# Moving weight splits out of the half tile, and output weights out of the opening of the last attention

**Profile.** The page is one execution under the profiler, slowest core; times in us unless marked ns, Lnnn a source line. Parts: engine busy times, 40 slices in busy tenths (PEclk is TensorE's granted clock), DMA queues, the critical chain, the costliest instruction groups (busy, mean ns, idle before and its releaser), DMA issues.

```text
span 2171.5 us, 28876 instructions
## 1 busy us (share of the span) xinstructions
PE 2130.3 (98%) x10334; PEld 1785.0 (82%) x10334; DVE 1024.7 (47%) x1716; ACT 919.5 (42%) x1366; POOL 939.5 (43%) x812
## 2 busy tenths in 40 slices
PE   8999999999999999999999999999999899999996
PEld 7888888888888888888888888888888788888884
DVE  7888885423233244332222222222222234989887
ACT  5444544422223232244444544444444553455452
POOL 3322144300000022246566575665655941368685
PEclk9999999999999999999999999999999999999998
DMA  7132244212020123434344353453443651322312
GB/s 247 50 94 97 69 143 147 79 68 78 0 77 27 50 78 40 111 117 146 112 143 144 105 159 102 146 159 101 150 127 117 204 193 55 121 64 65 125 44 78
DMA packets 116094, 229.64 MB, mean 106 GB/s; under 512 B 36872, under 2 KB 37913, under 8 KB 115740
## 3 DMA queue, kind: packets, MB, share of 16 engines
q1 hardware_dynamic: 106828, 201.79, 30.5%
q0 software_dynamic: 9184, 26.76, 3.6%
HBM read 187.59 MB, written 40.93 MB: 105 GB/s over the span
## 4 chain that ended last, share of the span: by engine, by line
PE 84%; DVE 5%; POOL 5%; issue 3%; DMA 1%; ACT 1%; SPq 0%; POOLq 0%; DVEq 0%; ACTq 0%
PE bank L117 15%; PE bank L118 15%; PE bank L119 15%; PE pair L118 12%; PE pair L117 12%; PE pair L119 12%; PE bank L1168 2%; PE pair L1833 1%; POOL ml_w L1469 1%; POOL a_prob L470 1%; PE bank L1029 1%; DVE a_mass L811 1%; POOL a_normed L511 1%; POOL a_normed L508 1%; DMA x_tiles<-x 1%
## 5 line engine op out<-in xcount | busy, mean ns | idle before, releaser
L1477 DVE TENSOR_TENSOR ml_h<-pair,ml_h 128x512 fp32r<-128x512 f32 (+1 forms) x272 | 183.7, 675 | 916.2 <-ACT pair L1632 915.8
L1632 ACT ACTIVATE ml_h<-pair,ml_b 128x512 fp32r<-128x512 f32 (+1 forms) x272 | 184.1, 677 | 836.6 <-PE pair L119 828.2
L1469 POOL TENSOR_TENSOR ml_w<-ml_stage,ml_w 128x1024 fp32r<-128x1024 f32 x176 | 422.9, 2403 | 0.0
L117 PE MATMUL bank<-ml_w,ml_h 128*128 128x512 f32 x1056 | 415.7, 394 | 3.6 <-DVE ml_h L1477 3.6
L117 PE MATMUL pair<-xt,ml_w 128*128 128x512 f32 (+1 forms) x1088 | 416.5, 383 | 0.0
L119 PE MATMUL pair<-xt,ml_w 128*128 128x512 f32 (+1 forms) x1088 | 416.5, 383 | 0.0
L118 PE MATMUL pair<-xt,ml_w 128*128 128x512 f32 (+1 forms) x1088 | 416.5, 383 | 0.0
L118 PE MATMUL bank<-ml_w,ml_h 128*128 128x512 f32 x1056 | 411.6, 390 | 0.0
L119 PE MATMUL bank<-ml_w,ml_h 128*128 128x512 f32 x1056 | 411.5, 390 | 0.0
L117 PEld LDWEIGHTS pair<-xt,ml_w 128*128 128x128 f32 x1088 | 204.6, 188 | 40.6
L118 PEld LDWEIGHTS pair<-xt,ml_w 128*128 128x128 f32 x1088 | 204.5, 188 | 40.1
(11 more groups left out here) (207 smaller groups left out, 3329.8 us busy)
## 6 DMA issues: line engine op xcount, KB each, us to landing
ml_stage<-w_all SPq DMA_DIRECT2D x176, 512.5 KB, 3.6
x_tiles<-x SPq DMA_DIRECT2D x23, 1024.0 KB, 7.6
a_res<-x SPq DMA_DIRECT2D x16, 1024.0 KB, 7.8
ml_other<-w_all SPq DMA_DIRECT2D x32, 256.5 KB, 5.9
ml_res<-x SPq DMA_DIRECT2D x8, 1024.0 KB, 5.6
x<-a_res SPq DMA_DIRECT2D x7, 1024.0 KB, 4.4
x1s<-ml_res SPq DMA_DIRECT2D x7, 1024.0 KB, 4.3
out<-a_res SPq DMA_DIRECT2D x7, 1024.0 KB, 4.5
```

What stands on the lines that cost most here:

```text
L117: pe.matmul(out, w[0], x[1], start=start, stop=False)
L1469: pool.tensor_tensor(w[:, 1], stage[:, ring, 0:2 * D], w[:, 0].bitcast(F32), ALU.subtract).then_inc(w_ready, 1)
L1477: dve.tensor_tensor(h_hl[:, j % 2, 1, 0:n], hid_bank[j % 2][:, 0:n], h_hl[:, j % 2, 0, 0:n].bitcast(F32), ALU.subtract).then_inc(hid_ready, 1)
L1632: last = act.activation(dst, hid_bank[j % 2][:, 0:n], ACT.Relu, bias=b1[:, j:j + 1])
```

**Starting point.**

| | before |
|---|---|
| median of 3 runs | 2173.97 us (2172.16 to 2175.35) |
| profiled execution: its own time | 2173.63 us |
| profiled execution: span | 2171.5 us |
| TensorE busy | 2130.3 us (98%) |
| VectorE busy | 1024.7 us (47%) |
| ScalarE busy | 919.5 us (42%) |
| GpSimd busy | 939.5 us (43%) |
| granted clock of TensorE, mean | 0.995 |

**Reference program.**

```
x = x + tanh(g_xattn[0]) * L0_xattn(layernorm(x), ctx)        # 16 heads, 64 keys, causal mask
x = x + tanh(g_ffn[0])   * L0_ffn(layernorm(x))               # relu(x@sw1+sb1)@sw2+sb2, and one of two experts by argmax
x = x + tanh(g_xattn[1]) * L1_xattn(layernorm(x), ctx)        # biases on q, k, v and the output
x = x + tanh(g_ffn[1])   * L1_ffn                             # only layernorm(y)*ln_g + ln_b of y is seen here, after the attention's sum
x: (4, 1024, 512) float32, context: (4, 64, 512)
```

**Patch.** In the half tile, pieces are split five ahead in place of eight, so that 13 and not 16 splits stand in it, and none in its first three iterations; the late tile splits two pieces in each of its first three iterations to come back to eight ahead. The half tile's residual rows are gathered by GpSimd in iteration 8 in place of 6, and their lists are loaded within the half tile, no longer in the late tile. The late tile's places are permuted so that the output weights' room is free after piece 13; ScalarE makes their high half in the late tile's last iteration, GpSimd their low half at the start of the last attention, and VectorE no longer makes it. VectorE scales the three rows (output bias, gain, bias of the last norm) inside the first attention step, after its second transposes, in place of before the step. The context and key weights are loaded two pieces earlier.

```diff
--- before.py
+++ after.py
@@ -186,8 +186,9 @@
     c_in, c_split, c_ready, k_split, k_ready, v_in, v_split, v_ready, valued, k_stored, v_stored = (
         sem(name + n) for n in ("c_in", "c_split", "c_ready", "k_split", "k_ready", "v_in", "v_split", "v_ready",
                                 "valued", "k_stored", "v_stored"))
+    wo_ready = sem(name + "wo_ready")
     if not final:
-        wo_ready, wq_ready = sem(name + "wo_ready"), sem(name + "wq_ready")
+        wq_ready = sem(name + "wq_ready")
     k_in = [sem(f"{name}k_in{n}") for n in range(2)]
     x_first = [sem(f"{name}x_first{n}") for n in range(SUB)]
     (cleared, small_in, w_hi, w_ready, k_loaded, v_loaded, stored, normed_x, norm_chain, rstd_done, norm_ready, full,
@@ -354,10 +355,10 @@
 
     def early_sync(sp, j, piece_done, before):
 
-        if j == 11:
+        if j == 9:
             load_context(sp)
             load_biases(sp)
-        if j == 13:
+        if j == 11:
             sp.wait_ge(piece_done, before + 1)
             load_keys_weight(sp)
 
@@ -527,11 +528,18 @@
             if j >= 14:
                 normalise(0, 0, j - 14)
 
+        def low_output_weights():
+            pool.wait_ge(w_hi, 2)
+            for h in range(2):
+                ks = slice(2 * h, 2 * h + 2)
+                pool.tensor_tensor(wo_hl[:, 1, ks], wo_raw[:, ks], wo_hl[:, 0, ks].bitcast(F32),
+                                   ALU.subtract).then_inc(wo_ready, 1)
+
         def opening():
             if final:
                 for i in (2, 3):
                     normalise(0, 0, i)
-                pool.wait_ge(rows_done, 3)
+                low_output_weights()
             else:
                 clear_keys(pool)
                 clear_values(pool)
@@ -543,11 +551,7 @@
                 norm_terms(1)
                 for i in range(SUB):
                     normalise(0, 0, i)
-                pool.wait_ge(w_hi, 2)
-                for h in range(2):
-                    ks = slice(2 * h, 2 * h + 2)
-                    pool.tensor_tensor(wo_hl[:, 1, ks], wo_raw[:, ks], wo_hl[:, 0, ks].bitcast(F32),
-                                       ALU.subtract).then_inc(wo_ready, 1)
+                low_output_weights()
 
         def step(s):
             if final and s.has_last:
@@ -555,6 +559,8 @@
             if s.has_w:
                 norm_terms(s.u + 2)
             if final:
+                if isinstance(s.u, int) and s.u == 0:
+                    pool.wait_ge(rows_done, 3)
                 pool.wait_ge(res_loaded[s.par], 16 * (s.pair + 1))
                 pool.tensor_tensor(res[:, s.par], res[:, s.par],
                                    rows[:, 0, :].unsqueeze(1).to_broadcast([P, SUB, D]),
@@ -608,8 +614,8 @@
         dve.tensor_tensor(wv_hl[:, 1, k], wv_raw[:, k], wv_hl[:, 0, k].bitcast(F32),
                           ALU.subtract).then_inc(v_ready, 1)
 
-    def early_scalar(act, j):
-        scalar(act, piece=j)
+    def early_scalar(act, j, piece_done, before):
+        scalar(act, piece=(j, piece_done, before))
 
     def early_vector(dve, j):
         vector(dve, piece=j)
@@ -677,7 +683,7 @@
                     ins = act.activation(xt_0[:, 0, a], open_bank(kind, a), ACT.Copy)
                 ins.then_inc(hi_done, 1)
 
-        def beside(j):
+        def beside(j, piece_done, before):
 
             if j == 2:
                 context_hi(act)
@@ -700,6 +706,8 @@
                 for h in range(2):
                     values_hi(act, h)
             if j == 15:
+                act.wait_ge(piece_done, before + 14)
+                weights_hi(1, wo_hl)
                 for use in XT_4:
                     open_hi(*use)
 
@@ -707,8 +715,6 @@
             if final:
                 for use in VALUES_2:
                     open_hi(*use)
-                act.wait_ge(mlp.piece_done, mlp.ALL_PIECES)
-                weights_hi(1, wo_hl)
                 return
             context_hi(act)
             for h in range(2):
@@ -759,7 +765,7 @@
                 exponent(s.u + 1, 1 - s.par, SUB - 1)
 
         if piece is not None:
-            return beside(piece)
+            return beside(*piece)
         steps(act, opening, step)
         if final:
             for i in range(SUB):
@@ -928,12 +934,6 @@
                 for b in range(2):
                     softmax_sum(0, 0, SUB - 2 + b)
                     open_lo(VALUE, b)
-                dve.wait_ge(core.gate_done, 1)
-                dve.wait_ge(rows_in, 48)
-                for r, by in enumerate((1, 3, 3)):
-                    dve.tensor_scalar(rows[:, r, :], rows[:, r, :], gate[:, by:by + 1], None,
-                                      ALU.mult).then_inc(rows_done, 1)
-                weights_lo(1, wo_hl)
                 return
             norm_stats(0, 0, 1)
             context_lo(dve)
@@ -967,6 +967,13 @@
                 softmax_sum(0, 0, i - 1)
             softmax_sum(0, 0, SUB - 1)
             dve.wait_ge(core.gate_done, 1)
+
+        def scale_rows():
+            dve.wait_ge(core.gate_done, 1)
+            dve.wait_ge(rows_in, 48)
+            for r, by in enumerate((1, 3, 3)):
+                dve.tensor_scalar(rows[:, r, :], rows[:, r, :], gate[:, by:by + 1], None,
+                                  ALU.mult).then_inc(rows_done, 1)
 
         kept = {}
 
@@ -1006,6 +1013,8 @@
                         last_biased(a)
                 for i in gains[kind, a] if final and not s.has_v else ():
                     last_gain(i)
+                if final and isinstance(s.u, int) and (s.u, kind, a) == (0, TURN, 1):
+                    scale_rows()
                 if final and not s.has_v and (kind, a) == (TURN, 3):
                     for i in range(SUB):
                         last_stats(kept[True], i)
@@ -1179,10 +1188,7 @@
                     mm = turn_x(s.par, a, bank[k % 4])
                 elif kind == OUT:
                     if isinstance(s.u, int) and (s.u, a) == (0, 0):
-                        if final:
-                            pe.wait_ge(w_ready, 2)
-                        else:
-                            pe.wait_ge(wo_ready, 2)
+                        pe.wait_ge(wo_ready, 2)
                     for g in range(KC):
                         if a == 0:
                             pe.wait_ge(free, s.after((PV, g)))
@@ -1217,7 +1223,7 @@
     ALL_PIECES = CH * (LATE + 1)
     ALL_CHUNKS = CH * (LATE - NS + 2)
     ALL_SCATTERED = 16 * (LIST // P)
-    AHEAD, FAR_AHEAD, RING = 3, 8, 4
+    AHEAD, FAR_AHEAD, LESS_AHEAD, RING = 3, 8, 5, 4
     LISTS_AFTER, EARLY = 15, 2
     EARLY_GROUPS = SUB * (NS - 1)
     EARLY_PLACED, PLACED, PLANNED = 10, 20, 30
@@ -1230,7 +1236,7 @@
              KV_AT, KV_AT + 8 * KB, PT_AT, PT_AT + 8 * KB, HT_AT, HT_AT + 8 * KB, RES_AT + 8 * KB,
              WO_AT, WO_AT + 8 * KB]
     w_hl = [at(f"ml_w{j}", [P, 2, 2 * D], SLOTS[j], F32R) for j in range(CH)]
-    LATE_SLOT = [0, 1, 2, 9, 7, 3, 4, 5, 6, 8, *range(10, CH)]
+    LATE_SLOT = [0, 1, 2, 9, 7, 3, 4, 5, 6, 8, 10, 11, 14, 15, 12, 13]
     x, xt = core.x[:, 0], core.xt
     h_hl = at("ml_h", [P, 2, 2, TILE], QT_AT + 4 * KB, F32R)
     fall_sum = at("ml_fall_sum", [P, 2, D], QT_AT + 12 * KB)
@@ -1317,6 +1323,24 @@
 
         return CH * (s - NS + 1) + j + 1 if streamed else j + 1
 
+    def splits_beside(s, j, kind):
+
+        if is_at(s, HALF_TILE) or kind is LATER:
+            k = j + LESS_AHEAD
+            if kind is LATER:
+                lost = FAR_AHEAD - LESS_AHEAD
+                first, last = (2 * j + LESS_AHEAD, 2 * j + LESS_AHEAD + 2) if j < lost else (j + FAR_AHEAD, j + FAR_AHEAD + 1)
+                return tuple((s, n) for n in range(first, min(last, CH)))
+            if k < CH:
+                return ((s, k),) if k >= FAR_AHEAD else ()
+            return ((s + 1, k - CH),)
+        if kind is FIRST and not is_at(s, NS - 1):
+            return ()
+        k = j + FAR_AHEAD
+        if k < CH:
+            return ((s, k),) if kind is ROUTED else ()
+        return ((s + 1, k - CH),)
+
     def weights(s, j):
         return w_hl[LATE_SLOT[j] if is_at(s, LATE) else j]
 
@@ -1399,8 +1423,6 @@
                 sp.wait_ge(scattered_out, 64 * (s - NS))
             sp.dma_start(res_list[:, 0:groups(s)], rows).then_inc(res_list_in, 16)
             sp.dma_start(fall[:, :], fallback[e]).then_inc(fall_in, 16)
-
-        half = {}
 
         def body(s, kind):
             if kind is FIRST:
@@ -1431,8 +1453,6 @@
                 for j in range(CH):
                     sp.wait_ge(w_ready, chunk(s, j - RING, True))
                     sp.dma_start(stage[:, j % RING, 0:WCOL], w_all[0][j]).then_inc(routed_in[j % RING], 16)
-                    if j == 1:
-                        residual_loads(HALF_TILE, half["rows"], half["expert"])
                     a1.early_sync(sp, j, piece_done, CH * LATE)
                 sp.wait_ge(scattered_out, ALL_SCATTERED)
                 sp.dma_start(res[:], x2v[NS]).then_inc(res_loaded, 16)
@@ -1442,13 +1462,12 @@
```

(22 more changed lines are left out.)

**After the run.** The edit cost 0.67% of the run time.

The kernel got slower: 2187.95 us (median of 4 runs, 2184.34 to 2190.39) against 2173.06 us before, a ratio of 1.0067 with a 95% interval of 1.0055 to 1.0079.

What follows compares the result with a forecast made beforehand. TensorE, busy for 98% of the span, was taken as the bound, so only its waits could give gains: 2173.97 - 1.2 (half tile) - 1.0 (attention opening) = about 2171.8 us, range 2167.0 to 2174.8.

Steps and rivals of the forecast that it cites:

- GpSimd would idle about 5 us: Half tile: GpSimd idles some 5 us for VectorE's statistics, then has rstd, five splits and the gather ahead.
- the half tile would gain about 1.2 us: Half tile: the piece freeing the last load comes about 1.0 us earlier; gain about 1.2 us, waits move to its end.
- the late tile would not notice: Late tile: no cost put down; the early output weights fit in idle time of ScalarE and GpSimd.
- the opening would gain about 1.0 us: Last attention's opening: fourth query's low half comes 0.7 us earlier, freeing a bank; gain about 1.0 of 2.7 us.
- The scaled rows were charged the 2.92 us: First attention step: 2.9 us of scaled rows on VectorE now stand before the fourth query's low half.
- strongest way out of its range: Half tile: GpSimd keeps up, all 5.9 us of waits and the lower clock after go, about 2166 us; faster 0.30.
- rows that block VectorE for 1 us: Last attention's opening: scaled rows block VectorE long enough to cost 1 us, for about 2174 us; slower 0.06.

Runs made afterwards that it cites:

- the opening's part alone: Only output weights and scaled rows moved, splits eight ahead, gather, lists and other loads as in the kernel before: 2169.24 us against 2171.64 us, ratio 0.9992.

**Why the prediction was wrong.**

**The main cause.** The change made GpSimd run weight splits without a break while VectorE had an operation with two inputs in SBUF to do, and VectorE was shut out meanwhile. In the half tile VectorE's add of the fallback row to the residual rows lasted 15.40 us in place of 2.66 and made TensorE wait 10.8 us; in the late tile the context's low half lasted 7.43 us in place of 2.76 and made it wait 5.3 us. With one operand of the add read from PSUM, and the rows gathered just as late, the add took 1.21 us and the kernel 2177.74 us. With GpSimd made to pause for both operations they took 1.22 and 1.23 us, and the kernel 2174.56 us. In that series the kernel before took 2171.64 us, so the loss of 0.67% fell to 0.29% and to 0.16%.

The Trainium skill, "SBUF — State Buffer", section "SBUF: two separate sides", says that VectorE and GpSimd take turns at one pair of SBUF ports, that a VectorE operation with two SBUF inputs needs it when GpSimd reads SBUF, and that the one who comes first keeps it for its whole instruction. The traces agree for the add: with two SBUF inputs it ended 1.08 us after GpSimd's last split, and with a PSUM operand it ran inside a split. In one point the measurement differs, and it decides: the loser did not get in at the end of the instruction it met, but let five more splits pass.

**That GpSimd would idle about 5 us for the half tile's statistics and then have rstd, five splits and the gather still ahead of it: right.** It idled 4.98 us.

**That the half tile would gain about 1.2 us: wrong, it lost 5.3 us.** This is the step that failed. The backlog of splits was priced only by when it would free the place for the last weight load. Nothing was charged for VectorE's add falling into an unbroken run of splits, and TensorE's waits in the half tile rose from 5.9 to 10.9 us.

What was priced came out about right, in traces of one execution each. The split that frees the last load's place ended at 1722.28 us in place of 1724.08, 1.2 us earlier counted from the tile's start. With one operand of the add in PSUM the half tile's waits were 4.1 us, 3.5 of them at its end. With the gather back in iteration 6, where it fits into GpSimd's idle time, they were 1.7 us, and the half tile took 51.1 us from its first relu to the late tile's first, against 62.4 us in the changed kernel and 57.0 us before (54.9 us with the opening's part alone, whose half tile is as before). So the later splits can gain in the half tile, once the add gets in; that kernel still took 0.14% longer than the one before, as the late tile's stall stayed.

The price of a meeting was to be seen before the change: the half tile's add, 1024 elements per partition, took 2.66 us there, longer than the full tiles' adds of 2048 elements. The view of that line over the whole kernel before (shortest, median and longest duration in ns, then the forms):

```profile
L1806 DVE TENSOR_TENSOR ml_res<-ml_res,ml_fall x9: 2280/2283/2659, 1023.5 to 1722.5; 128x2048 f32<-128x2048 f32 x8, 128x1024 f32<-128x1024 f32 x1
```

With GpSimd paused it takes 1.22 us, so 1.4 us of the 2.66 were already waiting for a split.

**That the late tile would not notice: wrong, it lost 7.9 us.** Two splits in each of its first three iterations left GpSimd with a run of splits just when the context's low half was due. The prediction put nothing down for that stage beyond the early output weights, which it took to fit in. About 2.6 of the 7.9 us are not wait but work behind it: when TensorE had stood for 5.29 us, its next matmuls came at steps of 0.43 us in place of 0.23, and the granted clock from 1765 to 1770 us was 0.50, the lower of its two levels (1.2 GHz).

**That the opening would gain about 1.0 us: right in kind, low in size.** In the trace of the changed kernel 1.67 us came back from the middle of the late tile to the first attention step. The scaled rows were charged the 2.92 us of the place they left; in the new place they took 1.25 us. In the old place they ended 1.1 us after a softmax product of GpSimd, so they had probably waited for it as well; no run tests that. The waits of TensorE for query halves in that step, 2.7 us, went, and 1.4 us of waiting for a transfer of the values came instead, which the forecast did not have. With this part of the change alone the kernel took 2169.24 us against 2171.64, with an interval of the ratio (0.9983 to 1.0001) that just holds no change.

**The other side.** The prediction's strongest way out of its range was a faster kernel, and it gave slower 0.06. The slower way it named, rows that block VectorE for 1 us, is not what happened.

**What stays open.** Why VectorE gets in at some borders between splits and not at others. With the gather two iterations earlier the add waited for one split (3.03 us) although the next had been ready for 3.0 us; in the changed kernel it let five borders pass, at each of which the next had been ready for 2.6 us or more. The context's low half let two pass in each of the three kernels that split two pieces at a time without a pause. It got in each time at the border where ScalarE's part of the next split was done only 0.1 us before or less, and the long add when the splits were over. So the long waits ended where GpSimd had hardly anything ready, but that is no rule for the short ones. Nor does the place in the split at which VectorE asked tell the cases apart in these traces.

**What to carry to other kernels.**

When work on GpSimd is moved or bunched, look for VectorE operations that read two SBUF tensors in the same stretch: price the new order by the longest unbroken run of GpSimd, not only by GpSimd's total. A VectorE operation whose duration does not follow its size (here 2.66 us for 1024 elements against 2.28 us for 2048) can be a sign of such a meeting already present. An operand in PSUM, or a pause of GpSimd at the right place, took it away here; the pause moved GpSimd's work onto the VectorE operations that came next.

**What the runs showed of the hardware that was not expected.**

- A waiting VectorE operation shows as a busy one: the add's 15.40 us hold about 1.1 us of work, so a higher busy time of VectorE can be waiting.
- The wait can outlast the GpSimd instruction it met by far: 15.40 us against splits of 2.4 us.
- GpSimd waits in turn: its operation on one element per partition took 1.10 to 1.19 us in place of 0.18 where VectorE had got in.
